# Two-layer attention block on one core: inputs loaded transposed and normalised on GpSimd, and half of fc2's columns in the next slot

## The edit

From the third sequence on, x comes a second time, transposed in DRAM (`x_T`), as ctx did already, and GpSimd normalises the transposed tiles. For that the means and deviations by token, still found from the tiles by token, are transposed on VectorE (128x32), stored to DRAM and loaded again as rows that every partition gets. ScalarE then reads SBUF in place of PSUM. fc2 is cut by columns: the first 128 stay in their slot (in two parts), the other 128 go to the next slot, save for the last three sequences; its sum is in Y2 in place of Y0. The gating of fc2's result and the final sum fall into slots of their own, `v_copy` goes ahead of `normalize` on VectorE, and `project_v` is always ahead of `scores_transposed` on TensorE. The rings of crT and xb grow (2 to 6, 6 to 7).

```diff
+def inputs_ahead(slots, slot):
+    n = single(-slots, slot)
+    return n if n is not None and n >= BY_TOKEN else None        # BY_TOKEN = 2, SPLIT = B - 3
...
 # SyncE
+            def load_transposed(n):
+                sp.wait_ge(in_h_ready, n - 1)
+                sp.dma_start(xrT[n % 2][:, :, :], a["x_T"][n].rearrange("(t p) q -> p t q", p=P)).then_inc(xrT_loaded[n % 2], 16)
+                load_context(n)
+
+            def spread_stats(n):
+                sp.wait_ge(in_st_turned, n - BY_TOKEN + 1)
+                after(sp, in_rows_loaded[n % 2], 32 * (n // 2 - 1))
+                sp.dma_start(in_dram[n % 2].rearrange("j (k i) -> k j i", k=4), in_stT[:, :]).then_inc(in_st_stored, 16)
+                sp.wait_ge(in_st_stored, 16 * (n - BY_TOKEN + 1))
+                sp.wait_ge(in_h_ready, n - 1)
+                for r, j in ((0, 0), (2, 4)):
+                    step = 2 - r // 2
+                    sp.dma_start(in_rows[n % 2][:, r:r + 2, :],
+                                 in_dram[n % 2][j:j + step + 1:step, :].unsqueeze(0).to_broadcast([P, 2, P]))\
+                        .then_inc(in_rows_loaded[n % 2], 16)
...
                 if single(4, slot) is not None:
                     load_gate(single(4, slot))
-                if task_fc2(slot) is not None:
-                    store(task_fc2(slot))
+                if inputs_ahead(2, slot) is not None:
+                    spread_stats(inputs_ahead(2, slot))
+                if task_y(slot) is not None:
+                    store(task_y(slot))
 # GpSimd
+            def normalize_inputs(n):
+                means, rstds = in_rows[n % 2][:, 0:2, :], in_rows[n % 2][:, 2:4, :]
+                pool.wait_ge(in_rows_loaded[n % 2], 32 * (n // 2))
+                pool.wait_ge(xrT_loaded[n % 2], 16 * (n // 2))
+                pool.wait_ge(crT_loaded[n % RAW], 16 * (n // RAW + 1))
+                pool.wait_ge(t0_copied, n)
+                for j, raw in enumerate((xrT[n % 2], crT[n % RAW])):
+                    nc.gpsimd.tensor_tensor(in_hnT[:, j, :, :], raw[:, :, :], means[:, j:j + 1, :].to_broadcast([P, KT, P]),
+                                            ALU.subtract).then_inc(in_centred, 1)
+                for j in range(2):
+                    pool.wait_ge(in_centred, 2 * (n - BY_TOKEN) + j + 1)
+                    last_op = nc.gpsimd.tensor_tensor(in_hnT[:, j, :, :], in_hnT[:, j, :, :],
+                                                      rstds[:, j:j + 1, :].to_broadcast([P, KT, P]), ALU.mult)
+                last_op.then_inc(in_h_ready, 1)
...
+                if inputs_ahead(1, slot) is not None:
+                    normalize_inputs(inputs_ahead(1, slot))
 # VectorE
+            def turn_stats(n):
+                dve.wait_ge(in_rstd_ready, n + 1)
+                after(dve, in_st_stored, 16 * (n - BY_TOKEN))
+                nc.vector.transpose(in_stT[:, :], in_st[:, :]).then_inc(in_st_turned, 1)
...
-                    normalize(slot, *task_a(slot))
                 if task_b(slot):
                     v_copy(slot, *task_b(slot))
+                if task_a(slot):
+                    normalize(slot, *task_a(slot))
...
-                if task_i(slot + 1) is not None and slot > 0 and slot + 1 != I1:
-                    input_normalize(task_i(slot + 1))
 # TensorE
+            def fc2(slot, n, half, m0, m1):
+                pe.wait_ge(gelu_done, n + 1)
+                after_task(pe, v_copied, last(task_b, slot))
+                c0 = half * P
+                for m in range(m0, m1):
+                    last_op = nc.tensor.matmul(Y2[:, D + c0:D + c0 + P], hT[:, m, :], w_fc2[:, m, c0:c0 + P],
+                                               start=m == 0, stop=m == MT - 1)
...
-                if task_b(slot) and slot % STEP != 0 and slot != B1:
+                if task_b(slot) and slot != B1:
                     project_v(slot, *task_b(slot))
...
-                if task_i(slot) is not None and slot != I1:
+                if task_i(slot) is not None and task_i(slot) < BY_TOKEN and slot != I1:
                     transpose_inputs(slot, task_i(slot))
...
                 if task_fc2(slot) is not None:
-                    fc2(slot, task_fc2(slot), 0)
+                    fc2(slot, task_fc2(slot), 0, 0, MT // 2)
+                elif task_fc2_end(slot) is not None:
+                    fc2(slot, task_fc2_end(slot), 1, 0, MT)
```

More of the change, by code:

```diff
@@ L38 @@
 SLOTS = STEP * (B - 1) + 18
+BY_TOKEN = 2
+SPLIT = B - 3
+RAW = 6
 SCALE = HD ** -0.5
@@ L100, in task_fc2, with task_fc2_end, task_y @@
     return single(17, slot)
+def task_fc2_end(slot):
+    n = single(17, slot)
+    if n is not None and n >= SPLIT:
+        return n
+    n = single(18, slot)
+    return n if n is not None and n < SPLIT else None
+def task_y(slot):
+    n = single(17, slot)
+    if n is not None and n >= SPLIT:
+        return n
+    n = single(19, slot)
+    return n if n is not None and n < SPLIT else None
+def inputs_ahead(slots, slot):
+    n = single(-slots, slot)
+    return n if n is not None and n >= BY_TOKEN else None
 def last(task, slot):
@@ L155, in build @@
         c_in = ring(2, "c_in", [P, D])
-        crT = ring(2, "crT", [P, KT, P])
-        xb = ring(6, "xb", [P, D])
+        xrT = ring(2, "xrT", [P, KT, P])
+        crT = ring(RAW, "crT", [P, KT, P])
+        xb = ring(7, "xb", [P, D])
         gate = ring(5, "gate", [P, 4, D])
@@ L160, in build @@
         in_stats = sb("in_stats", [P, 2, 6])
-        in_mv = sb("in_mv", [P, 2, 2])
+        in_st = sb("in_st", [P, 32])
+        in_mv = in_st[:, 0:4].rearrange("p (j s) -> p j s", j=2)
+        in_rstd = in_st[:, 4:6]
+        in_stT = sb("in_stT", [P, 32])
+        in_rows = ring(2, "in_rows", [P, 4, P])
         in_ve = sb("in_ve", [P, 2])
-        in_rstd = sb("in_rstd", [P, 2])
         in_hn = sb("in_hn", [P, 2, D])
+        in_hnT = in_hn[:, :, :].rearrange("p j (t q) -> p j t q", t=KT)
         cT = sb("cT", [P, KT, P])
@@ L224, in build @@
         in_h_ready = sem("in_h_ready")
+        in_st_turned = sem("in_st_turned")
+        in_st_stored = sem("in_st_stored")
+        in_centred = sem("in_centred")
         xb0_ready = sem("xb0_ready")
@@ L237, in build @@
         xc_loaded = sems("xc_loaded", 2)
-        crT_loaded = sems("crT_loaded", 2)
+        in_rows_loaded = sems("in_rows_loaded", 2)
+        xrT_loaded = sems("xrT_loaded", 2)
+        crT_loaded = sems("crT_loaded", RAW)
         gate_loaded = sems("gate_loaded", 5)
@@ L276, in build @@
         max_dram = [nc.dram_tensor(f"max_scratch{j}", (32, P), F32, kind="Internal").ap() for j in range(2)]
+        in_dram = [nc.dram_tensor(f"in_scratch{j}", (32, P), F32, kind="Internal").ap() for j in range(2)]
         gates_dram = nc.dram_tensor("gates_scratch", (B, 4 * D), F32, kind="Internal").ap()
@@ L295, in build @@
         (EXP_COND, COND_PLUS_1, COND_INVERTED, SILU_READY, SILU_TRANSPOSED, SILU_COPIED) = range(1, 7)
-        FILLED = 3 + 1 + LAYERS + 2
+        FILLED = 3 + 1 + LAYERS + 2 + 1
         NSS = M_SHSA
@@ L371, in load_context @@
             def load_context(n):
-                after(sp, v_done[2], n - 1)
-                sp.dma_start(crT[n % 2][:, :, :], a["ctx_T"][n].rearrange("(t p) q -> p t q", p=P)).then_inc(crT_loaded[n % 2], 16)
+                after(sp, v_done[2], n - RAW + 1)
+                sp.dma_start(crT[n % RAW][:, :, :], a["ctx_T"][n].rearrange("(t p) q -> p t q", p=P))\
+                    .then_inc(crT_loaded[n % RAW], 16)
+            def load_transposed(n):
[13 more added lines that the diff above has]
+                        .then_inc(in_rows_loaded[n % 2], 16)
             def load_gate(n):
@@ L390, in _ @@
                     store_gates()
-                if single(8, slot) is not None:
+                if single(8, slot) is not None and single(8, slot) < BY_TOKEN:
                     load_context(single(8, slot))
+                if inputs_ahead(4, slot) is not None:
+                    load_transposed(inputs_ahead(4, slot))
                 n = single(1, slot)
                 if n is not None and n + 2 < B:
-                    sp.wait_ge(in_h_ready, n + 1)
+                    sp.wait_ge(in_h_ready if n < BY_TOKEN else in_stat_done, n + 1)
                     sp.wait_ge(xb0_ready, n + 1)
@@ L422, in _ @@
                 nc.gpsimd.memset(nm[j][:, :], 0.0).then_inc(filled, 1)
+            nc.gpsimd.memset(in_st[:, :], 0.0).then_inc(filled, 1)
             pool.wait_ge(filled, FILLED)
@@ L455, in input_rstd @@
                 pool.wait_ge(in_ve_ready, n + 1)
-                after(pool, in_h_ready, n)
-                nc.gpsimd.tensor_tensor(in_rstd[:, :], in_ve[:, :], eps_pow[:, 2, :], ALU.pow)\
+                if n <= BY_TOKEN:
+                    after(pool, in_h_ready, n)
+                else:
+                    pool.wait_ge(in_st_turned, n - BY_TOKEN)
+                nc.gpsimd.tensor_tensor(in_rstd, in_ve[:, :], eps_pow[:, 2, :], ALU.pow)\
                     .then_inc(in_rstd_ready, 1)
```

(86 more changed lines are left out.)

## What the kernel has to compute

```python
def reference(x, ctx, cond, ...):                  # x, ctx: (64, 128, 256), cond: (64, 256)
    xq  = (1 + scale_q)  * ln(x)   + bias_q        # scales and biases: silu(cond) @ Wss + bss
    xkv = (1 + scale_kv) * ln(ctx) + bias_kv
    x = x + attend(xq @ Wq + bq, xkv @ Wkv + bkv) @ Wp + bp          # 16 heads of 16, softmax
    sh_sa, sc_sa, g_sa, sh_ff, sc_ff, g_ff = split(silu(cond) @ adaln_w + adaln_b, 6)
    xm = ln(x) * (1 + sc_sa) + sh_sa
    x = x + g_sa * (attend(xm @ qkv_w + qkv_b) @ sa_proj_w + sa_proj_b)
    x = x + attend(ln(x) @ q_w + q_b, ctx @ kv_w + kv_b) @ ca_proj_w + ca_proj_b
    xm = ln(x) * (1 + sc_ff) + sh_ff
    return x + g_ff * (gelu(xm @ fc1_w + fc1_b) @ fc2_w + fc2_b)
```

## The kernel as it stood

| before | |
|---|---|
| median of 3 runs | 1926.06 us |
| profiled execution, its own time and its span | 1924.68 us, 1922.9 us |
| TensorE busy, matmuls | 1852.2 us (96%) |
| VectorE busy | 1468.5 us (76%) |
| ScalarE busy | 1273.0 us (66%) |
| GpSimd busy | 581.0 us (30%) |
| mean granted TensorE clock | 0.979 |
| chain that ended last | TensorE 92%, VectorE 3% |
| GpSimd tensor_tensor of 128x256 (xb, line 479), mean of one | 0.731 us |
| kp DMA, issue to landing | 2.1 us |
| scores (line 813) begin, in three slots on end | 941.06, 951.35, 958.86, 969.30 us |

### Its profile

How to read it: one execution, slowest core, us unless ns; L and a number is a source line. 1 busy time by engine, 2 the same in 40 slices (tenths; PEclk the granted TensorE clock), 3 DMA queues, 4 the chain that set the end, 5 groups by cost and what they waited for, 6 DMA issues and landing times.

```text
span 1922.9 us, 61095 instructions
## 1 busy us (share of the span) xinstructions
PE 1852.2 (96%) x23754; PEld 1585.5 (82%) x23754; DVE 1468.5 (76%) x2584; ACT 1273.0 (66%) x2687; POOL 581.0 (30%) x988
## 2 busy tenths in 40 slices
PE   6789999999999999999999999999999999999986
PEld 5578888888888888888888888888888888888865
DVE  3478887888888878788888888878878888887752
ACT  2357767776676676777677677667677766766642
POOL 2233333333333333333333333323333333333210
PEclk8799999999999999999999999999999999999988
DMA  6343333333333333333333333333333333333310
GB/s 220 101 124 105 118 102 108 112 112 98 112 114 107 105 116 103 109 111 108 101 114 113 106 105 119 103 109 111 101 108 112 114 103 109 114 108 100 92 40 25
DMA packets 205564, 206.40 MB, mean 107 GB/s; under 512 B 50976, under 2 KB 188128, under 8 KB 205152
## 3 DMA queue, kind: packets, MB, share of 16 engines
q1 hardware_dynamic: 191664, 172.85, 29.4%
q0 software_dynamic: 13616, 29.65, 4.5%
HBM read 69.49 MB, written 11.80 MB: 42 GB/s over the span
## 4 chain that ended last, share of the span: by engine, by line
PE 92%; DVE 3%; issue 2%; ACT 1%; POOL 1%; DMA 1%; SPq 0%; ACTq 0%; DVEq 0%; POOLq 0%
PE ps_y L828 19%; PE ps_y L905 13%; PE ps_y L915 12%; PE ps_x L861 11%; PE ps_y L889 10%; PE ps_y L849 8%; PE ps_y L842 8%; PE ps_x L813 6%; PE ps_y L878 3%; PE ps_y L871 2%; DVE nm L662 1%; DVE rsum L654 1%; POOL rstd L470 0%; DMA o_sum<-att 0%; DVE stats L689 0%
## 5 line engine op out<-in xcount | busy, mean ns | idle before, releaser
L662 DVE TENSOR_REDUCE nm<-ps_x 128x16 f32<-128x2048 f32 x192 | 439.8, 2291 | 101.9 <-PE ps_x L813 101.6
L554 ACT ACTIVATE prob<-ps_x 128x1024 f32<-128x1024 f32 x384 | 372.4, 1022 | 210.7 <-PE ps_x L861 210.7
L654 DVE RECIPROCAL rsum<-o_sum 128x256 f32<-128x256 f32 x192 | 334.8, 1744 | 18.0 <-DMA o_sum<-att 18.0
L485 POOL DMA_DIRECT2D o_sum<-att x192 | 110.7, 577 | 707.8 <-ACT o_sum L564 694.7
L546 ACT ACTIVATE q<-ps_y,cols 128x128 f32<-128x128 f32 x384 | 120.4, 365 | 228.1 <-PE ps_y L828 228.1
L905 PE MATMUL ps_y<-mlpT,w_fc 128*128 128x128 f32 x2048 | 263.3, 283 | 0.9 <-ACT mlpT L508 0.9
L905 PEld LDWEIGHTS ps_y<-mlpT,w_fc 128*128 128x128 f32 x2048 | 245.8, 197 | 9.4 <-ACT mlpT L508 1.3
L915 PE MATMUL ps_y<-w_fc,hT 128*128 128x256 f32 x1024 | 248.0, 386 | 1.9 <-ACT hT L572 1.5
L861 PEld LDWEIGHTS ps_x<-qp,kp 17*128 17x128 f32 x6144 | 193.0, 189 | 68.8 <-issue 68.8
L861 PE MATMUL ps_x<-qp,kp 17*128 17x128 f32 x6144 | 229.9, 287 | 4.4 <-DVE nm L662 3.3
L828 PE MATMUL ps_y<-xT,w_q 128*128 128x128 f32 x1536 | 225.7, 291 | 3.8 <-ACT cT L508 2.8
(11 more groups left out here) (86 smaller groups left out, 2754.7 us busy)
## 6 DMA issues: line engine op xcount, KB each, us to landing
gate<-gates_scratch SPq DMA_DIRECT2D x64, 512.0 KB, 4.1
qp<-q SPq DMA_DIRECT2D x192, 128.0 KB, 2.0
kp<-k SPq DMA_DIRECT2D x192, 128.0 KB, 2.1
o_sum<-att POOLq DMA_DIRECT2D x384, 64.0 KB, 1.8
qp<-q SPq DMA_DIRECT2D x192, 112.0 KB, 2.3
kp<-k SPq DMA_DIRECT2D x192, 112.0 KB, 2.2
x_in<-in_x SPq DMA_DIRECT2D x64, 128.0 KB, 2.1
c_in<-in_ctx SPq DMA_DIRECT2D x64, 128.0 KB, 2.2
```

The source lines that it names most:

```text
L554: nc.scalar.activation(prob[:, :, 2 * e:2 * e + 2, :], x_of[:, :, 2 * e:2 * e + 2, :], ACT.Exp, scale=SCALE).then_inc(done[l], 1)
L654: nc.vector.reciprocal(flat(rsum[:, :, :]), o_and_sum[:, 1, :]).then_inc(sum_inverted[l], 1)
L662: nc.vector.tensor_reduce(nm[slot % 2][:, 0:H].rearrange("p (c g) -> p g c", g=G), x_of, AX.X, ALU.max, negate=True).then_inc(max_done[l], 1)
```

## On the chip

Run time went up by 6.3%.

The changed kernel takes 2046.96 us, the median of 4 runs (2040.48 to 2060.18), against 1927.0 us (4 runs, 1925.02 to 1929.61) before: ratio 1.063, 95% interval 1.0574 to 1.0687. It is 120 us slower. The profiled execution took 2040.48 us, its span is 2038.7 us, and the mean granted TensorE clock fell from 0.979 to 0.949.

The account below looks back on a forecast made before the run. TensorE was taken to set the pace: 31.0 us of transposes removed, 7.5 us of fc2 added, net -23.5 us from 1927.0 us, balance worth little; likeliest 1903 us, range 1885 to 1925.

Parts of the forecast that it names:

- this way to a slower time: SyncE's queue: store, wait and broadcasts delay kp 0.6 us a sequence; 38 us lost, about 1941 us; all slower times 0.12.
- TensorE's work: Middle of the kernel: TensorE, busy 99.67 of 100 us, sets the pace, so its work gives the sum.
- The balance between the slots: Half of fc2 moves from the 10.3 us slot to the 7.5 us one; worth little, since TensorE hardly waits.
- fc2 in two column halves: fc2 on TensorE: 32 instructions of 128 columns for 16 of 256; +0.12 us a sequence, +7.5 us.
- The transposes: TensorE's four input transposes, dropped for 62 of 64 sequences: 0.50 us each time, 31.0 us gained.
- GpSimd had room: GpSimd takes four passes of about 0.73 us; at 3.2 us busy in 10 it has room.

## Afterwards

### Why the prediction was wrong

**The main cause.** The kernel became slower, by 120 us, because SyncE's queue, which works in order, stood still for 2.5 us in every sequence until a small store of statistics had landed, and then had to send the row loads, the store of y and the load of transposed x ahead of q's pads, the DMAs that spread q's heads over the partitions. In the slot that holds fc2 the first of them had gone out 3.3 us after the slot's scores began; with the change it went out 5.0 us after, in the median of 54 slots. The scores of the next slot then waited 1.5 us a sequence, 50.4 us in a stretch of 1000 us where it had been 1.2, and 23 of 53 of those slots ran in part at the lower clock. Issuing that store one slot earlier, with nothing else changed, took the kernel from 2046.96 to 1899.63 us; putting two such stores with their waits into a kernel with the inputs taken in as before and the half of fc2 moved took that one from 1905.67 to 2064.82 us. One such store with its wait, without the other DMAs, took it only to 1920.96 us.

**The step that failed.** The prediction named this way to a slower time but gave all slower times together a chance of 0.12 and this one a price of 0.6 us a sequence (its 38 us count 64 sequences; the 62 that take the new way make 37), and it summed up TensorE's work as if nothing else could set the pace. It did not add up the queue: before the change the queue was idle for 3.4 us ahead of q in the fc2 slot (940.97 to 944.40 us in the timeline), and what the diff puts there took some 5 us in the changed kernel. The prediction also took no account of what a wait does to the clock. A wait of 2.9 us ended at 902.88 us, and the granted clock from 902 to 910 us was 0.58; and the slot that takes in a sequence went from 8.66 us with the store moved to 9.47 us. Waits and clock together cost 2.2 us a sequence, not 0.6.

**The balance between the slots was mis-sized.** fc2 in two column halves was priced at +7.5 us, and moving one of them was called worth little, since TensorE hardly waited. The price was right: by the starts of TensorE's instructions fc2 took 3.65 us a sequence before, and 3.77 us in halves. The balance was not: with the inputs taken in as before and the half moved, the kernel gained 22 us (1927.34 to 1905.67). The fc2 slot lost 1.65 us, and the slot that takes in a sequence gained only 1.44, though the half takes 1.79 us there. The instructions ahead of the transposes of hn and of the scores took 0.25 us less, with the gaps behind them, and the output projection, behind which the projection of v now stands, 0.09 us less. With the fc1 slot that makes 0.23 us a sequence, 14 us in all; most of the rest came about in the last slots.

**The transposes were mis-sized as well.** Leaving them out was priced at 0.50 us each time, 31.0 us in all. With the queue out of the way their 0.49 us did go, but the half of fc2 in the same slot took 0.10 us more (1.79 to 1.89), and the slot lost only 9.02 - 8.66 = 0.36 us; the fc2 slot gave back 0.06 us. The whole kernel gained 6.0 us (1905.67 to 1899.63), for with the new input way it was 4.7 us behind by the 25th scores, and it lost another 4 us in the last slots. That the forecast of 1903 us lies near the 1899.63 us of the kernel with the store moved is an accident: a gain too large and a balance put at nothing make up for each other.

**What held.** GpSimd had room: its four passes cost it 183 us more, and no wait of TensorE from 700 to 1700 us goes back to them. The added bytes of the rows did no harm; with the rows loaded to one partition only, the kernel still took 2040.69 us. The short slot was not the cause by itself: the kernel with the half moved and the inputs as before has it too, and took 1905.67 us. The halves also belong together: with all of fc2 back in its slot and the new input way kept, the kernel took 2068.01 us, as the slot that takes in a sequence then had too little work for TensorE and the clock fell in the slot behind it.

**Open.** By how much each of the DMAs behind the wait adds to the delay was not tried one by one, nor what makes the lower clock follow one wait and not the next: the 23 slots at the lower clock came behind waits of 1.3 to 3.6 us, the 30 others behind waits of 0.2 to 2.1 us.

### What to carry to other kernels

A queue that issues DMAs in order is an engine with a schedule of its own: before a wait is put on it, add up what it does between the previous task and the next urgent DMA, and compare that with the slack that the timeline shows there. A trip through DRAM belongs in two slots, the store in one and the load in the next, so that the landing is over before anyone asks for it. When a slot is shortened, check every chain that used to fit into it, and what fills TensorE in its neighbours.

### What was not expected of the hardware

The granted clock fell after short waits. In the changed kernel no wait for the scores from 700 to 1700 us was over 3.6 us, and still 23 of the 53 slots that take in a sequence were in part at the lower clock and took 10.53 us, where the others took 8.66; the lower clock made up a third of the loss. With all of fc2 back in its slot, TensorE was idle for 1.0 of the 7 us of one such slot, with no single wait over 0.7 us, and the granted clock of the next 13 us was 0.87; behind another, with 1.4 of 8 us idle, it stayed at 1.00.

A delay on the queue cost little within its slack, and more than itself past it. In the kernel without the new input way, one store with its wait cost 15 us, and 0.1 us a sequence once the slots were full; the second cost 144 us more, or 2.3 us a sequence for a delay of q that grew by 2.0 us.
